# Two dense groups in the middle of a mixture-of-experts kernel, ten places for slots' rows, and another front

### Which function is being tuned?

```python
def _L0_cond_ref(x, cat_ids, W, b):
    selected_W = W[cat_ids]
    selected_b = b[cat_ids]
    return jnp.einsum('bti,bio->bto', x, selected_W) + selected_b[:, None, :]

def _L0_ffn_ref(x, gate_w, We):
    top_k = 2
    logits = jnp.einsum('btd,ed->bte', x, gate_w)
    top_val, top_idx = jax.lax.top_k(logits, top_k)
    top_w = jax.nn.softmax(top_val, axis=-1)
    y_all = jnp.einsum('btd,edm->btem', x, We)
    x_experts = jnp.take_along_axis(y_all, top_idx[..., None], axis=2)
    return jnp.sum(x_experts * top_w[..., None], axis=2)

x = x + _L0_ffn_ref(_L0_cond_ref(x, itok_B_0_30, L0_cond_W, L0_cond_b), L0_ffn_gate_w, L0_ffn_We)
```

### Which lines change?

One dense group (the 16th) becomes two, the 4th and the 9th (numbers 3 and 8), and the 16th goes the way of the others; so 28 tiles are stored by pairs instead of 30, and `SLOTS` is 55 instead of 57. Of the 16 dense banks 13 are computed in the condition steps 5 to 14, one or two behind the work of the step (`DENSE_AT`), and three behind the last step. The tokens' weights are worked out on GpSimd instead of VectorE. `LOADS`, the number of places for slots' rows, goes from 6 to 10, and `OUTS`, the places for slots' results, from 4 to 6. PE loads the words of all slots in one call instead of one call a word. At the front, two small loads change queue, the expert matrices come behind the first groups' condition matrices, and ScalarE copies the first turned x and the gate before it issues the store of zeros to `rows_dram` and the loads of the third and fourth group's x.

```diff
-DENSE = 2
+
+
+DENSE = (3, 8)
+DENSE_AT = {5: 2, 6: 1, 7: 2, 8: 1, 9: 2, 10: 1, 11: 1, 12: 1, 13: 1, 14: 1}
 RING = 8
 AHEAD = 4
 WRING = 3
 SMALL = 4
-LOADS = 6
-OUTS = 4
+LOADS = 10
+OUTS = 6
...
-    SG = GROUPS - DENSE // G
+    SPARSE = [g for g in range(GROUPS) if g not in DENSE]
+    SG = len(SPARSE)
...
-            load_we(0)
-            load_we(1)
+            sp.dma_start(cats_all[:], cat.partition_broadcast(ROWS_C)).then_inc(small_in, 16)
+            sp.dma_start(gate_sb[:], gate).then_inc(small_in, 16)
             sp.wait_ge(cats_in, 16)
...
                 load_group(g)
-                if g < WRING:
-                    for e in range(2 + 2 * g, 4 + 2 * g):
+                if g < 2:
+                    for e in range(g * E // 2, (g + 1) * E // 2):
                         load_we(e)
+            store_dense(0)
             for j in range(RING):
 
-                sp.wait_ge(kept[j], 16 * G * len(range(j, SG, RING)))
+                sp.wait_ge(kept[j], 16 * G * len([g for g in SPARSE if g % RING == j]))
             sp.wait_ge(tab_ok, 1)
             for s in range(SLOTS):
                 load_slot(s)
                 if s == LOADS:
-                    for t in range(G):
-                        sp.wait_ge(added, (t + 1) * E)
-                        sp.dma_start(out_t[ST + t], acc_d[:, t, 1, :]).then_inc(stored, 16)
-            sp.wait_ge(stored, 16 * G)
...
+            def row_weights(g):
+                j = g % SMALL
+                pool.wait_ge(wone_ok, g + 1)
+                nc.gpsimd.tensor_tensor(w_two[:, j], w_one[:, j], ex[:, j], ALU.mult).then_inc(wtwo_ok, 1)
+                pool.wait_ge(wtwo_ok, g + 1)
+                nc.gpsimd.tensor_tensor(w_gap[:, j], w_one[:, j], w_two[:, j], ALU.subtract).then_inc(wgap_ok, 1)
+                pool.wait_ge(wgap_ok, g + 1)
+                pool.wait_ge(swap_ok, g + 1)
+                nc.gpsimd.tensor_tensor(w_move[:, j], w_gap[:, j], swap[:, j], ALU.mult).then_inc(wmove_ok, 1)
+                pool.wait_ge(wmove_ok, g + 1)
+                if g - RING in DENSE:
...
+                nc.gpsimd.tensor_tensor(rows[:, g % RING, :, 2 * D], w_move[:, j], w_two[:, j],
+                                        ALU.add).then_inc(wrow_ok, 1)
+                nc.gpsimd.tensor_tensor(rows[:, g % RING, :, 2 * D + 1], w_one[:, j], w_move[:, j],
+                                        ALU.subtract).then_inc(wrow_ok, 1)
...
-            for g in range(SG + 1):
+            for g in range(GROUPS + 1):
                 if g == 1:
                     constants()
                     pool.wait_ge(bordered, 16)
-                if g < SG:
+                if g in SPARSE:
                     numbers(g)
                     count(g)
-                if g >= 1:
+                if g < GROUPS:
+                    row_weights(g)
+                if g - 1 in SPARSE:
                     keep(g - 1)
...
+            def dense_high(g):
+                di = DENSE.index(g)
+                act.wait_ge(hf_ok, g + 1)
+                nc.scalar.activation(d_hi[:, di], h_f[:, g % 2], ACT.Copy).then_inc(dhi_ok, 1)
+
+                nc.scalar.activation(acc_d[:, di, :, 1, :], rows[:, g % RING, :, D:2 * D], ACT.Copy).then_inc(accx_ok, 1)
...
             load_x(0)
-            load_x(1)
-            act.dma_start(gate_sb[:], gate).then_inc(small_in, 16)
-            act.dma_start(cats_all[:], cat.partition_broadcast(ROWS_C)).then_inc(small_in, 16)
             for n in range(PARTS):
                 act.dma_start(bias_f[n * C:(n + 1) * C, :], bias).then_inc(small_in, 16)
+            load_x(1)
+            x_copy(0)
+            act.wait_ge(gate_pe, 1)
+            nc.scalar.activation(gate_f[:], ps_rank[:, 0:K * E].rearrange("p (k e) -> p k e", k=K),
+                                 ACT.Copy).then_inc(gatef_ok, 1)
             act.wait_ge(zeros_ok, 1)
             act.dma_start(rows_dram.rearrange("(m r) w -> r m w", r=2 * SIDE)[SIDE - P // 2:SIDE + P // 2],
                           zeros[:].unsqueeze(1).to_broadcast([P, BORDERS, RW])).then_inc(bordered, 16)
             for g in range(2, AHEAD):
                 load_x(g)
-            x_copy(0)
-            act.wait_ge(gate_pe, 1)
-            nc.scalar.activation(gate_f[:], ps_rank[:, 0:K * E].rearrange("p (k e) -> p k e", k=K),
-                                 ACT.Copy).then_inc(gatef_ok, 1)
             for g in range(-1, GROUPS):
                 if g + 2 < GROUPS:
                     x_copy(g + 2)
                 if g + 1 < GROUPS:
                     h_rows(g + 1)
                     h_copy(g + 1)
-                if g + 1 == GROUPS - 1:
-                    act.wait_ge(hf_ok, GROUPS)
-                    nc.scalar.activation(d_hi[:], h_f[:, (GROUPS - 1) % 2], ACT.Copy).then_inc(dhi_ok, 1)
+                if g + 1 in DENSE:
+                    dense_high(g + 1)
...
+            def dense_low(g):
+                di = DENSE.index(g)
+                dve.wait_ge(dhi_ok, di + 1)
+                nc.vector.tensor_tensor(d_lo[:, di], h_f[:, g % 2], d_hi[:, di].bitcast(F32),
+                                        ALU.subtract).then_inc(dlo_ok, 1)
+
+            def dense_weights(g):
+                di, j = DENSE.index(g), g % SMALL
+                dve.wait_ge(wrow_ok, 2 * (g + 1))
+                dve.wait_ge(filled, 11)
+                for t in range(G):
+                    nc.vector.tensor_scalar(wt_a[:, di, t], iota_e[:], lo_e[:, j, t:t + 1],
+                                            rows[:, g % RING, t, 2 * D:2 * D + 1], ALU.is_equal, ALU.mult).then_inc(wt_ok, 1)
+                    nc.vector.tensor_scalar(wt_b[:, di, t], iota_e[:], hi_e[:, j, t:t + 1],
+                                            rows[:, g % RING, t, 2 * D + 1:2 * D + 2], ALU.is_equal, ALU.mult).then_inc(wt_ok, 1)
+                dve.wait_ge(wt_ok, (2 * G + 1) * di + 2 * G)
+                nc.vector.tensor_tensor(wt[:, di], wt_a[:, di], wt_b[:, di], ALU.add).then_inc(wt_ok, 1)
+
+            def add_bank(n):
+                di, t, b = n // GROUP_BANKS, n // DBANKS % G, n % DBANKS
+                if n % GROUP_BANKS == 0:
+                    dve.wait_ge(wt_ok, (2 * G + 1) * (di + 1))
+                    dve.wait_ge(accx_ok, di + 1)
+                dve.wait_ge(banked, n + 1)
+                for half in range(2):
+                    e = b * 2 + half
+                    if e:
+                        dve.wait_ge(added, 2 * n + half)
+                    nc.vector.scalar_tensor_tensor(
+                        out=acc_d[:, di, t, e % 2, :], in0=ps_exp[n % BANKS][:, half * D:(half + 1) * D],
+                        scalar=wt[:, di, t, e:e + 1], in1=acc_d[:, di, t, (e + 1) % 2, :], op0=ALU.mult,
+                        op1=ALU.add).then_inc(added, 1)
+
+            summed_banks = 0
+            for g in range(GROUPS):
+                if g in DENSE:
+                    dense_low(g)
                 gating(g)
-                if g >= 1:
+                if g - 1 in SPARSE:
                     places(g - 1)
+                if g - 1 in DENSE:
+                    dense_weights(g - 1)
                 if g in WE_AT:
                     for e in range(WE_AT.index(g) * 2, WE_AT.index(g) * 2 + 2):
                         we_low(e)
-            dve.wait_ge(dhi_ok, 1)
-            nc.vector.tensor_tensor(d_lo[:], h_f[:, (GROUPS - 1) % 2], d_hi[:].bitcast(F32), ALU.subtract).then_inc(dlo_ok, 1)
-            places(SG - 1)
+                for _ in range(DENSE_AT.get(g, 0)):
+                    add_bank(summed_banks)
+                    summed_banks += 1
+            places(GROUPS - 1)
...
-            gating(GROUPS - 1)
...
+            for n in range(summed_banks, DENSE_BANKS):
+                add_bank(n)
...
-            pe.wait_ge(upper_ok, 1)
-            pe.wait_ge(filled, 8)
-            pe.wait_ge(gatef_ok, 1)
+            done = 0
             for g in range(-1, GROUPS):
                 if g + 2 < GROUPS:
                     turn(g + 2)
                 if g + 1 < GROUPS:
                     cond(g + 1)
+                if g == 0:
+                    pe.wait_ge(gatef_ok, 1)
                 if 0 <= g:
                     gates(g)
-                if 0 <= g - 1 < SG:
+                if g - 1 in SPARSE:
                     ranks(g - 1)
                 if g + 1 < GROUPS:
                     back(g + 1)
+                for _ in range(DENSE_AT.get(g, 0)):
+                    dense(done)
+                    done += 1
+            ranks(GROUPS - 1)
             pe.wait_ge(seen_ok, SG + 1)
             pe.wait_ge(xturn_ok, GROUPS)
             nc.tensor.matmul(ps_turn[0:NS, 0, 0, 0:PAIRS], ones_b[:, 0:NS], seen[:, SG % 2],
                              start=True, stop=True).then_inc(counted, 1)
-            pe.wait_ge(welo_ok, E)
-            pe.wait_ge(dlo_ok, 1)
-            for n in range(BANKS):
+            for n in range(done, DENSE_BANKS):
                 dense(n)
```

(7 more changed lines are left out.)

### Where does the old version spend its time?

One profiled execution on the slowest core, in us unless ns is written; L12 is line 12 of the kernel. 1 busy time (PEld: TensorE's weight loads), 2 busy tenths in 40 slices (PEclk: granted clock), 3 DMA queues, 4 the chain that ended last, 5 costly groups with the idle time before them and its releaser, 6 DMA issues.

```text
span 255.1 us, 6279 instructions
## 1 busy us (share of the span) xinstructions
PE 198.1 (78%) x1538; PEld 165.0 (65%) x1538; DVE 151.9 (60%) x721; ACT 58.0 (23%) x132; POOL 102.6 (40%) x179
## 2 busy tenths in 40 slices
PE   1053999886997979594908997999797999989930
PEld 1031577664665656573708996989697899879930
DVE  0400099967185567888513767778576788677740
ACT  0041166542242333300002121212111222112100
POOL 4000053774345454550000455454454546454550
PEclk9998599998699999868865999999999999999995
DMA  6999989999989994244400676576756567685300
GB/s 216 339 396 388 369 259 322 321 367 368 354 289 343 361 361 181 84 168 123 126 0 0 164 196 197 144 220 172 198 149 197 163 177 221 158 212 156 86 0 0
DMA packets 31491, 54.50 MB, mean 214 GB/s; under 512 B 4783, under 2 KB 11295, under 8 KB 31458
## 3 DMA queue, kind: packets, MB, share of 16 engines
q1 hardware_dynamic: 19890, 34.20, 45.4%
q0 software_dynamic: 5136, 11.88, 12.1%
q10 hardware_dynamic: 6432, 8.03, 9.4%
HBM read 38.26 MB, written 19.36 MB: 226 GB/s over the span
## 4 chain that ended last, share of the span: by engine, by line
PE 46%; DMA 35%; DVE 6%; issue 5%; SPq 2%; ACTq 1%; ACT 1%; POOL 1%; POOLq 0%
DMA rows<-x_dram 21%; PE ps_exp L829 19%; DMA slot_rows<-rows_dram 13%; PE ps_cond L755 7%; PE ps_exp L803 6%; PE ps_gate L775 4%; DVE acc L712 3%; PE ps_turn L738 3%; PE ps_back L766 2%; SPq L280 1%; PE ps_cond L748 1%; PE ps_back L813 1%; PE ps_cond L813 1%; PE ps_turn L813 1%; POOL out_dram L408 1%
## 5 line engine op out<-in xcount | busy, mean ns | idle before, releaser
L408 POOL DMA_INDIRECT out_dram<-acc,index x57 | 56.0, 983 | 78.8 <-DVE index L698 72.3
L829 PE MATMUL ps_exp<-we_hi,s_hi 128*128 x228 | 70.3, 308 | 0.4 <-DVE s_lo L689 0.3
L829 PE MATMUL ps_exp<-we_lo,s_hi 128*128 x228 | 65.0, 285 | 0.0
L829 PE MATMUL ps_exp<-we_hi,s_lo 128*128 x228 | 64.7, 284 | 0.0
L829 PEld LDWEIGHTS ps_exp<-we_hi,s_hi 128*128 128x128 f32 x228 | 43.7, 192 | 4.1 <-issue 3.4
L829 PEld LDWEIGHTS ps_exp<-we_lo,s_hi 128*128 128x128 f32 x228 | 43.8, 192 | 0.1
L829 PEld LDWEIGHTS ps_exp<-we_hi,s_lo 128*128 128x128 f32 x228 | 43.7, 192 | 0.0
L712 DVE SCALAR_TENSOR_TENSOR acc<-ps_exp,slot_rows 128x256 f32<-128x256 f32 x57 | 27.6, 484 | 23.0 <-PE ps_exp L829 23.0
L391 POOL DMA_INDIRECT rows_dram<-rows,place x30 | 30.0, 1000 | 22.2 <-DVE place L567 11.8
L755 PE MATMUL ps_cond<-w_sb,x_turn 128*64 128x256 f32 x256 | 37.5, 426 | 0.0
L738 PE MATMUL ps_turn<-ident,rows 128*128 128x128 f32 x64 | 13.1, 335 | 23.1 <-DMA rows<-x_dram 15.1
(11 more groups left out here) (140 smaller groups left out, 293.7 us busy)
## 6 DMA issues: line engine op xcount, KB each, us to landing
w_sb<-W_dram SPq DMA_DIRECT2D x64, 256.0 KB, 5.1
slot_rows<-rows_dram SPq DMA_DIRECT2D x57, 258.0 KB, 3.1
rows<-x_dram ACTq DMA_DIRECT2D x16, 256.0 KB, 5.7
rows_dram<-zeros ACTq DMA_DIRECT2D x1, 3612.0 KB, 20.1
we_f<-We_dram SPq DMA_DIRECT2D x8, 256.0 KB, 8.4
out_dram<-acc,index POOLq DMA_INDIRECT x57, 3.3
rows_dram<-rows,place POOLq DMA_INDIRECT x30, 5.4
out_dram<-acc_d SPq DMA_DIRECT2D x2, 128.0 KB, 3.7
```

What stands on the lines that cost most here:

```text
L408: pool.indirect_dma_start(out_rows, bass.IndirectOffsetOnAxis(ap=index[:, s % OUTS:s % OUTS + 1], axis=0), acc[:, s % OUTS, 1, :], None, b ...
L829: last = nc.tensor.matmul(ps_exp[n % BANKS][:, half * D:(half + 1) * D], h[:, j, k], w[:, k, bass.ds(c, D)], start=first, stop=(k == K - 1 ...
```

### How fast was the old version?

| | |
|---|---|
| device time, median of 3 runs (lowest to highest) | 254.56 us (253.87 to 258.77) |
| profiled execution: its time, its span | 256.84 us, 255.1 us |
| TensorE clock granted, mean over the span | 0.922 |
| busy: PE, PEld, DVE, ACT, POOL | 198.1, 165.0, 151.9, 58.0, 102.6 us |
| DMA moved | 54.50 MB, mean 214 GB/s |

### What happened to the run time?

The kernel now needs 6.6% less time.

| | before | after |
|---|---|---|
| device time, median (all executions) | 256.66 us (253.87 to 265.62) | 238.69 us (236.92 to 244.45) |
| ratio to before, undisturbed executions | | 0.934, 95% interval 0.922 to 0.947 |
| span of the profiled execution | 255.1 us | 235.0 us |
| last gating begins on PE | 104.6 us | 113.2 us |
| first turn of a slot begins | 134.5 us | 132.1 us |

The kernel is 6.6% faster, about 17 us; the two profiled spans lie 20.1 us apart, as the profiled execution of before (256.84 us) was about 3 us above the quickest of that kernel (253.87).

A forecast was written before the change was run, and what follows sets the result against it. The prediction took DMA to bound the condition steps up to 103 us and PE to set the end afterwards. Its terms, 10 - 14.7 - 12.5 + 1, gave -16 us: 238.5 us, range 231 to 247.

The forecast's parts named there:

- The slots: Slots' stretch: 55 slots at 1.72 us, 94.6 us plus one or two of waits, for 57 at 1.90; -12.5 us.
- The banks in the steps: Condition steps 5 to 14: thirteen moved banks, about half hidden in free time and gaps, last gating ends at 113; +10 us.
- My upper bound: Condition steps: the thirteen moved banks cost 22.6 us at most, at 1.74 us a bank.
- From the gating to the slots: Behind the last gating: 8.7 us of banks and about 6 of 6.95 us of issue go; -14.7 us.
- The front: Kernel's start: zeros' store and third group's x shift against each other, DMA being full; 0 to +2 us.
- The way to the other side: Condition steps: banks at half clock fill no gap, steps end some 35 us later, about 262 us; slower given 0.02.

### Why the time fell, and why the prediction was right in its total

**The main cause is the ring of slots' rows.** The kernel is 17 us faster (ratio 0.934), and giving the kernel before ten places for slots' rows (with six for results) and nothing else took its median from 257.48 to 245.46 us, 12.0 us; in the profiled executions its 57 slots took 1.70 us each instead of 1.94, 13.6 us in all. Taken out of the kernel after, the same two rings cost 8.3 us of span (ratio 0.968 instead of 0.934). With the places for results alone put back to four, the slots kept 1.69 us and the time stayed (237.74 us). A place is freed when its slot is summed. With six, the load of slot s + 6 can only be issued then. PE turns slot s + 6 before it multiplies slot s + 4, so between the last matmul of slot s and that turn stand three slots, 3 x 1.64 = 4.9 us. The sums (1.0 us), SP's reading of a row number (0.7) and the median landing (3.3) need 5.0 us, and landings reached 5.1 us in the kernel before. So even a usual load was on the edge, and a slow one stopped PE: behind a landing of 4.33 us PE's turn came 2.70 us after the one before it instead of 1.64. With ten places seven slots stand between, 11.5 us. (The prediction gave a load eight slots' time; it is seven, and three instead of four with six places, which only makes the old ring tighter than I thought.) The loads took as long as before, 3.4 us against 3.3.

The Trainium skill says on its page "DMA: Bandwidth & Descriptors", section "Rules for kernel authors", that a transfer should be issued early and waited for late, so that its fixed cost overlaps. This trace agrees: PE's 6.8 us of waits for slots' rows are gone. The Trainium skill's page "DMA: Bandwidth & Descriptors", section "Anatomy of one DMA — SWDGE (gpsimd) path", puts a transfer at about 2.0 us plus its bytes over 436 GB/s; an estimate by it for 258 KB is 2.6 us. The first load of a slot here, issued from SP and not from GpSimd, took 2.70.

**The slots (forecast 12.5 us less, measured 17.4).** The mechanism was right and the size too small. I put the pace of before at 1.90 us, with the end at 243.0 us; that was the end of an earlier slot's sum on the chain, and the last matmul ended at 244.8, so the pace was 1.94. The new pace was forecast at 1.72 us and one or two of waits, and came to 1.69 with none: PE is busy 70.0 of 70 us. (In the middle a slot takes 1.64, 0.22 for its turn and 1.42 for its matmuls, where I had read 1.70; the first slots, at half clock, raise the mean.) Of the 17.4 us, 13.6 are what the rings alone took off, and two slots fewer are 2 x 1.69 = 3.4.

**The banks in the steps (forecast +10, measured +8.1 at the chain's last gating row, +8.6 at the last group's gating).** This held, and so did the reason that about half is hidden: with all banks behind the steps, 13 banks stood in one row of 18.0 us, while the last gating came 8.3 us earlier; the kernel's span was 10.1 us longer. My upper bound was too large: I took 1.74 us a bank from the five that stood alone, which ran at a granted clock of 0.80, and at full clock a bank takes 1.38, so that 13 are 18.0 us and not 22.6. Each step had about one bank's room beside the wait for x. From turn to turn a step with one bank lasts 5.6 us (91.53 to 97.11) and one with two 7.0 (66.63 to 73.58); the steps of before took 5.5 on average while DMA set them (51.59 to 95.67 us for eight). Without its bank of 1.4 us a step would need 4.2, so one bank fits in nearly free and the second of a pair is paid.

**From the gating to the slots (forecast -14.7, measured -10.5 from the gating on the chain to the first turn, 31.3 us before and 20.75 after).** This is the step that failed: I counted 6 of the 6.95 us in which PE only read words as gone. PE spent 5.65 us between the table and the first turn, 1.3 less. Read one by one at the new place the words took 9.3 us. In the kernel before reading took 9.9 us (124.5 to 134.4), and 3.0 of them passed while the last dense banks were still running on PE. So the one call is worth 3.6 us, as it saves loads (one of 1.53 us instead of 14 of 0.30) but none of the checks behind them, 0.28 us a word; and moving the banks away laid open 3.0 us that they had covered. Even a free reading would have given only 1.57 us, as the first slot's rows landed at 130.5 us: the last group is now a stored one, and its count, store and landing hold the loads back.

**The front (forecast 0 to +2).** No effect that can be seen: with the old front back the kernel took 236.31 us (ratio 0.937 against 0.934), and its points lie within the spread of the traces.

**The total** (forecast -16 us and 238.5; measured 238.69 us, ratio 0.934 or about -17) hides errors of both signs. Between the two profiled executions the terms are +8.1 for the steps, -10.5 up to the first turn, -17.4 for the slots and -0.3 behind them: -20.1, where I had +10, -14.7, -12.5 and +1. The slots gave 4.9 us more, the way to them 4.2 less, and the profiled execution of before was itself some 3 us above the two quickest of that kernel (256.84 against 253.87 and 254.56), so the measured gains in this sum are together some 3 us too large. That the total came out within 0.2 us is luck. The way to the other side, banks at half clock with nothing hidden, did not come (I priced it at 35 us, while 13 banks of 1.74 us, doubled, are 45, and of 1.38 us 36): the granted clock was 1.00 from 46 to 101 us against 0.94 before, when PE had stood waiting for x between steps. It was at half speed elsewhere: 0.50 (before) and 0.53 (after) from 130 to 135 us, behind the idle stretch in which the words are read. The Trainium skill's page "TensorE: Matmul & The Clock Gate", section "HAM oscillation — how this bites in real kernels", describes matmuls that wait for DMA between bursts and so start cold. In both traces the matmuls behind the idle stretch start at half clock, though PE waited for its words there and not for DMA.

**What stays open.** The rings are worth 13.6 us in the slots of the kernel before and 9.5 in those of the kernel after (102.5 against 93.0), though both have the same slots' code. With six places about as many intervals from turn to turn were above 1.8 us (21 in the one, 23 in the other), but they were longer in the kernel before: 13.3 us above the pace against 9.1. The median landing was 3.3 and 3.4 us, the longest 5.1 and 4.3. What made the longest landings longer was not isolated. Nor do the parts add up exactly: the rings alone are worth about 12 us and everything else about 8 (the kernel with both rings back, ratio 0.968), together 20, and the whole change gave 17.

### What carries over to other kernels?

Where a buffer is freed by the last stage of a pipeline and filled by a transfer, count the time that the transfer has: the places, less the slots that the first stage is ahead of the freeing one (here three of six), times the pace. Compare it with the sum of freeing, issue and landing, taking a long landing and not the median; if they are near each other, more places are a small change that can be tried alone (here four more gave about 12 us). Work moved under a stretch that DMA bounds costs only what exceeds its free time (here 5 to 9 of 18 us), but ask also what it covered at its old place: sequencer work that was hidden behind it comes to light. When a total is right, check the terms, as two that are off by 5 us can hide each other.

### What did the runs show of the hardware that was not expected?

Reading 14 words from SBUF into PE's registers took 9.28 us one by one, 0.66 us a word, and 5.65 us in one call. A single load took 0.30 us and the load of all 14 took 1.53; the two instructions behind each word, taken here for checks of bounds, add 0.28 us a word in either form. PE's sequencer began the reading 3.0 us before the matmuls queued ahead of it had ended, in the kernel before and again with 13 banks in a row, so that much of it was hidden. A turn that had waited for its rows was mostly followed by a slot of about 1.95 us instead of 1.64, which the recorded idle time does not show. Executions of kernels with the same steps differed by up to 3.8 us in when the last gating began (109.8 to 113.6 us), more than the front or the way of reading words changed.
